# A two-layer sequence kernel: the piece orders of four engines in the delta stage laid out anew

**Profiler page.** One profiled execution on the slowest core, in us unless ns is written; L12 is line 12 of the kernel. 1 busy time (PEld: TensorE's weight loads), 2 busy tenths in 40 slices (PEclk: granted clock), 3 DMA queues, 4 the chain that ended last, 5 costly groups with the idle time before them and its releaser, 6 DMA issues.

```text
span 2445.3 us, 51805 instructions
## 1 busy us (share of the span) xinstructions
PE 2191.9 (90%) x15089; PEld 1740.3 (71%) x15089; DVE 1690.1 (69%) x5026; ACT 1224.6 (50%) x3278; POOL 1260.9 (52%) x1802
## 2 busy tenths in 40 slices
PE   4888888888878569999999999999999999999997
PEld 4787787778777447777777777777767777776765
DVE  3688888887786126676766667676777767677774
ACT  3555555555553015555555555555555555555553
POOL 1545645655654144544545454554656565565653
PEclk9899999999999569999999999999999999999999
DMA  3000000000000410000000000000000000000000
GB/s 95 1 6 5 10 5 5 9 5 5 7 8 5 154 36 1 1 0 0 0 0 0 0 0 0 0 0 5 10 13 9 13 9 13 13 9 13 9 13 9
DMA packets 28454, 30.40 MB, mean 12 GB/s; under 512 B 5353, under 2 KB 27207, under 8 KB 28359
## 3 DMA queue, kind: packets, MB, share of 16 engines
q1 hardware_dynamic: 26632, 28.88, 3.6%
q10 hardware_dynamic: 1728, 0.26, 0.1%
HBM read 20.75 MB, written 8.39 MB: 12 GB/s over the span
## 4 chain that ended last, share of the span: by engine, by line
PE 56%; issue 3%; POOL 2%; DVE 1%; POOLq 0%; DVEq 0%; ACT 0%
PE f_H L1322 13%; PE f_H L1334 7%; PE f_F L1228 7%; PE f_F L1229 7%; PE f_O L1280 5%; PE f_T L1264 5%; PE f_S L1253 4%; PE f_H L1289 3%; PE f_F L1238 2%; PE f_H L1325 1%; POOL f_rstd L1727 1%; PE f_H L1302 1%; DVE f_x L1439 1%; PE f_H L1296 1%; PE f_H L1309 1%
## 5 line engine op out<-in xcount | busy, mean ns | idle before, releaser
L1322 PE MATMUL f_H<-f_zT,r_w 128*128 128x128 f32 x2560 | 331.7, 283 | 2.5 <-ACT f_gel L1607 1.2
L1322 PEld LDWEIGHTS f_H<-f_zT,r_w 128*128 128x128 f32 x2560 | 302.2, 193 | 25.1 <-issue 10.6
L1667 POOL TENSOR_TENSOR f_rot<-f_rc,f_rs 128x512 f32<-128x512 f32 x128 | 163.0, 1274 | 224.9 <-DVE f_rs L1399 222.0
L1579 ACT ACTIVATE f_E<-f_masked,f_nmax 128x256 f32<-128x256 f32 x512 | 255.4, 503 | 40.8 <-DVE f_nmax L1412 39.4
L1412 DVE CUSTOM_DVE_ANT_0 f_masked<-r_mask,f_S 128x256 f32<-128x256 f32 x512 | 189.3, 416 | 124.5 <-PE f_S L1253 121.7
L1432 DVE COPY f_ET<-f_T 128x512 f32<-128x512 f32 x256 | 174.9, 683 | 75.2 <-PE f_T L1264 75.1
L1661 POOL TENSOR_TENSOR f_rn<-f_rf,r_nhalf 128x8 f32<-128x8 f32 x128 | 213.9, 1671 | 10.7
L1228 PE MATMUL f_F<-r_wqkv,f_xT 128*128 128x512 f32 x384 | 200.0, 603 | 0.7 <-ACT f_xT L1540 0.5
L1229 PE MATMUL f_F<-r_wqkv,f_xT 128*128 128x512 f32 x384 | 198.3, 598 | 0.0
L1425 DVE TENSOR_SCALAR f_E<-f_E,f_rsum 128x256 f32<-128x256 f32 x512 | 189.5, 412 | 9.1
L1334 PE MATMUL f_H<-r_w,r_uT 128*128 128x256 f32 x768 | 176.5, 379 | 0.7 <-ACT f_gel L1611 0.5
(11 more groups left out here) (231 smaller groups left out, 5387.9 us busy)
## 6 DMA issues: line engine op xcount, KB each, us to landing
x_norm<-r_X SPq DMA_DIRECT2D x32, 128.0 KB, 1.7
f_xn<-x_norm SPq DMA_DIRECT2D x32, 128.0 KB, 2.0
out_dram<-f_y SPq DMA_DIRECT2D x32, 128.0 KB, 1.7
r_X<-in_x_dram SPq DMA_DIRECT2D x2, 1792.0 KB, 11.4
r_wqkv<-in_wqkv_dram SPq DMA_DIRECT2D x1, 3072.0 KB
r_w<-in_w_dram SPq DMA_DIRECT2D x2, 1364.0 KB, 11.6
r_rope<-in_rope_dram SPq DMA_DIRECT2D x1, 2048.0 KB
r_w<-in_w_dram SPq DMA_DIRECT2D x2, 640.0 KB
```

The lines of the kernel that those rows point to most:

```text
L1322: mm = pe.matmul(bank[:, i * W:(i + 1) * W], w1[:, l, k, cols], zT[:, k, :], start=(k == 0), stop=(k == 1))
L1579: e = act.activation(E[g % 2][:, j, :], masked[g % 2][:, j, :], ACT.Exp, scale=-1.0, bias=nmax[:, h:h + 1], accum_out=psum_e[:, h:h + 1])
```

**Old kernel.**

| what | before |
|---|---|
| median of 3 runs | 2452.28 us (2448.37 to 2452.88) |
| profiled execution, its own time / its span | 2447.05 us / 2445.3 us |
| mean granted clock of TensorE | 0.966 |
| PE busy over the span | 2191.9 us (90%) |
| DVE busy over the span | 1690.1 us (69%) |
| ACT busy over the span | 1224.6 us (50%) |
| POOL busy over the span | 1260.9 us (52%) |

**Task.**

```python
q = silu(short_conv(hidden_states @ Wq, conv_q))
k = silu(short_conv(hidden_states @ Wk, conv_k))
v = silu(short_conv(hidden_states @ Wv, conv_v))
mix_inp = silu(short_conv(hidden_states @ Wmix, conv_mix))
q = silu(q)
k = silu(k)
...
beta = jax.nn.sigmoid(hidden_states @ Wb)
...
o_d, S = delta_rule_chunkwise(q_d, k_d, v_d, beta_d)
...
gamma = jax.nn.sigmoid(hidden_states @ Wdec)
...
ema_out, ema_state = ema_rule(v_d, gamma_d)
...
mix = jax.nn.sigmoid(mix_inp + mix_bias)
o = (1.0 - mix[..., None]) * o_d + mix[..., None] * ema_out
o = rms_norm(o, rms_w)
out = o.reshape(b, l, H * dv) @ Wo
```

**Patch.** The four strings are replaced. Each engine's new string has as many letters of each kind as the old one, so each engine executes the same pieces with the same waits, in another interleaving. The n-th D, E, P or F of a string is the n-th yield of that generator on that engine.

```diff
--- before.py
+++ after.py
@@ -373,10 +373,10 @@
-        ORDER_PE = "DEDEEDDPPPDDPEDEPDEDDPDDPDDFDDDFDDEEDDEFDFDFDEDFD"
-        ORDER_DVE = "EFFFDFFDFDEDFEDDEDFDEDDDFEDFDDEDFFDDDFEDDDFEDDFDE"
-        ORDER_ACT = "DDEDPDPFEDPDFEEPDDPFDDFFEDDFFFEFDDF"
-        ORDER_POOL = "PDDDDPDDEDFDFDDFDDFEF"
+        ORDER_PE = "EDDEEDEEPDDPDPEDPPDPDDDDPDDFEDDEDFDDEDEDFDDFDFDFD"
+        ORDER_DVE = "EFEFFFDFDFDEDFEDDEDDFDDEEFDDFDDDFFDDEFDDEDDFEDDFD"
+        ORDER_ACT = "DEDEDPDFPDFPDEEPDDPFDEFDFEDFDFDFFDF"
+        ORDER_POOL = "DPDDDEDFDDDFDPDEDDFFF"
         def bank_for_projections(own, others, w, use):
 
             return freed_pair(own, w, use) if use else freed_pair(others, w - 1, 0)
```

**Predicted.** Neither TensorE nor VectorE is full in the delta stage, so only waits move: 1.8 - 0.5 = 1.3 us a step, 18 us over about 14 steps, some 16 us after fill and drain. Predicted 2436 us, 8 in 10 between 2416 and 2458.

**Effect.** New time over old: 0.9892, so faster.

| | before | after |
|---|---|---|
| median | 2450.51 us (2448.37 to 2452.88, 4 runs) | 2424.56 us (2423.7 to 2425.64, 4 runs) |
| ratio to before | | 0.9892, 95% interval 0.988 to 0.9905 |
| span of the profiled execution | 2445.3 us | 2422.3 us |
| first r to fifteenth r | 649.1 us | 619.9 us |

The kernel became about 26 us faster; the two profiled executions lie 23.0 us apart. The attention layers behind the delta stage are as they were: from the start of the sixteenth pair's first r to the end of the span it is 1650.9 us before and 1652.9 us after. So the gain lies in the steps of the delta stage.

A forecast was written before the change was run, and what follows sets the result against it.

The forecast's parts named there:

- the give-back: Mid-step on TensorE's chain: tanh ahead of the first projection frees its banks some 2 us later, costing 0.5 us a step.
- the loss at the fill: At the delta stage's fill and drain: a little is lost, leaving some 16 us of the 18 us gain.
- r follows the last doubling about 1.8 us earlier: At the step's seam: with X written before the last doublings, r directly follows the last doubling, about 1.8 us earlier.
- VectorE writes X in a stretch where it had idle time: Before the last doublings: VectorE's idle time there takes the write of X, so r comes about 1.8 us earlier.
- 1.3 us a step net: Each full delta-stage step: 1.8 us gained at the seam less 0.5 us given back, over about 14 steps 18 us.
- its step of 44.8 us: Delta stage before the change: about 44.8 us a step, 681 us over some 15.2 steps, leaving TensorE about 6 us idle.

**Why the prediction was right in its direction, and which of its steps failed.**

The prediction was 2436 us, between 2416 and 2458; the kernel took 2424.56 us against 2450.51 us. It forecast about 16 us gained and about 26 were. That the total lay well inside the range is in part luck: the give-back that it counted had the wrong sign, some 10 us over 14 steps, and the loss at the fill was put some 4 us too low, so that two errors partly cancel.

**Main cause.** In the old order GpSimd computed the roots of the layer norm between its two last long pieces of a step. VectorE's write of X, the layer norm's result, waited for them. VectorE's r, which TensorE's second state product needs, came behind X, and TensorE waited 1.52 us for r. GpSimd's timeline before, ahead of the r that starts at 439.64 us:

```profile
433.73 1.64 POOL L970 TENSOR_TENSOR a_R<-a_LT,a_tables 128x256 f32<-128x256 f32 x2 [1.33 <-ACT a_LT L866]
435.45 1.44 POOL L975 TENSOR_TENSOR a_R<-r_ident,a_R 128x256 f32<-128x256 f32 x2
...
438.16 0.60 POOL L1006 TENSOR_TENSOR a_rstd<-a_ve,r_nhalf 128x1 f32<-128x1 f32 x1
```

From 433.73 us GpSimd works without a pause until the second root is done at 438.76 us, and X and r follow. The new order computes the roots ahead of both long pieces. With VectorE's X behind the last doubling in the new order, the root's place alone decides between 2423.0 us (early) and 2474.5 us (late). With only the later half of the new lists on the old kernel, an early root and an early X give 2435.9 us, and both put back give 2471.3 us. So the gain needs the early root.

The table of stretches shows how. With X last in the new order, the last product comes 17.0 us behind the gate transpose, with the root early or late, against 17.8 us in the old kernel. With the root late, r nevertheless comes 20.65 us behind the gate transpose, no earlier than the 20.16 us of the old kernel; with the root early it comes after 19.29 us. A late root hides what the other letters bring forward. How much it cost in the old order by itself is not shown: there VectorE waited for it 7.5 us in all, in 15 waits, and the old order with its root alone moved was not run.

The early root isn't all of the gain: the later half of the lists, root included, gave 14.7 us, and the first half 11.4 us more on top, but nothing measurable by itself (ratio 0.9987, 0.9971 to 1.0004). By itself the first half shortened only the stretch from r to the gate transpose, by 0.67 us a step. On top of the later half it shortened that stretch by 0.25 us, the one up to the last product by 0.41 us and the gap before r by 0.39 us. By itself it left both as they were, 17.80 and 2.36 us. The late root of the old kernel may be what held the gap there; that was not tested.

**"r follows the last doubling about 1.8 us earlier."** This was measured as told: the gap from TensorE's last doubling product to r fell from 2.36 to 0.56 us a step, 25 us over 14 steps. It fits the whole gain so well that it looks like the proof. It is not. With X alone put back between doubling and r, the gap is 2.26 us again and the kernel takes 2423.0 us, the same as with the small gap. The stretch ahead of the last product is 0.74 us shorter then and the one behind r 0.85 us, which pays for the gap.

**"VectorE writes X in a stretch where it had idle time."** This step failed. VectorE's idle time in that stretch was a wait for ScalarE's result, 2.03 us in the timeline of VectorE after:

```profile
429.89 0.42 DVE L714 TENSOR_TENSOR a_PT<-a_FB,a_tables 128x256 f32<-128x256 f32 x1 [2.03 <-ACT a_LT L866]
```

X stands behind that wait, ahead of the last G (VectorE's input to the last doubling product), so TensorE waits 0.76 us for G. Moving X behind the doubling shortened the stretch up to the last product from 17.77 to 17.03 us. The writes cost about the same in either place. Moving X was worth nothing, 2424.6 us with X early and 2423.0 us with X last; moving the root was worth 51.5 us.

**"0.5 us a step is given back, because the tanh holds up the first projection's banks."** The sign was wrong. (The tanh is the one over the averages, which ScalarE now takes ahead of reading the first projection.) The stretch from r to the gate transpose became shorter, 26.20 to 25.95 us, and with the swap on ScalarE undone it was 27.76 us and the kernel 2444.4 us. The tanh feeds VectorE's next long piece, which then waits 1.52 us for it. In the steps whose stretch was not lengthened (11 of 14 before, 9 of 14 after) it fell from 25.7 to 25.1 us; the others, 3 before and 5 after, run partly at a lowered clock and took back more than half of that.

**"A little less at the fill and drain", some 2 us.** Mis-sized: the first r came at 120.3 us instead of 114.6, a loss of 5.7 us. It belongs to the first half of the lists, since with the later half alone it came at 114.6 and with the first half alone at 121.2. In the fill of the kernel after, ScalarE stood 7.02 us for the taps with the projection behind it, and TensorE stood 6.68 us for that projection, in the timelines of ScalarE and TensorE:

```profile
43.09 1.06 ACT L831 ACTIVATE a_th<-a_conv 128x1024 f32<-128x1024 f32 x1 [7.02 <-DVE a_conv L648]
...
47.52 1.22 PE L480 MATMUL a_FC<-a_xT,a_wgate 128*128 128x128 f32 x4 [6.68 <-ACT a_gth L810]
48.53 3.62 PE L467 MATMUL a_FB<-a_xT,a_wA 128*128 128x128 f32 x16
```

That wait is in the trace, but it did not set the first r: with the swap undone the first r came only 1.8 us earlier. What else the first half delays there stays open.

**The sum of the two profiled executions.** Fill +5.7 us; the 14 steps -29.2 us (gap -25.3, r to gate transpose -3.4, the rest -0.5); the last step before the drain -1.4 us; behind it +1.9 us. Together -23.0 us. The prediction's 1.3 us a step net was 2.1 us; its step of 44.8 us is 46.4 us over these 14 steps, because the last step ahead of the drain, which took 30.7 us, was in its mean.

**What to carry to other kernels.**

When engines pass small results in a ring, look at what stands ahead of the small operation in its own engine's queue: two roots of 0.6 us each behind 3 us of independent work held back r and with it the step, though their engine was half idle. A gap that closes by just the measured gain is not yet its cause. Put back one piece at a time; here moving the piece that stood in the gap was worth nothing, and moving the root that it waits for was worth 51.5 us in the new order, part of it by a clock that fell. And before work is moved into an engine's idle time, see on which side of that wait it will stand.

**What the runs showed of the hardware.**

**The clock often falls behind a wait of TensorE of 2.5 us.** The seam is the stretch from the last doubling product to the products behind the first r. In the one profiled execution of each kernel, the 13 steps from the second to the fourteenth r were counted by TensorE's longest wait at the seam and by whether the granted clock fell to its lower level within 3 us of r. With waits of 2.50 to 2.72 us it fell in 11 of 13 steps of the changed kernel with X and root last, and in 13 of 13 of the later half with both last. With waits of 1.42 to 1.56 us it fell in 3 of 13 steps of the kernel before, in 2 of 13 with the first half alone, and in 3 of the 7 such steps of the changed kernel with X last. With waits of at most 0.90 us it fell there in none of 45: the other 6 steps of that kernel, and 13 each of the kernel after, of the later half alone, and of the one with ScalarE's projection first. The lower rate shows in the fill of the kernel after: behind the wait of 6.68 us sixteen products of L467 took 3.62 us, at a granted clock of 0.50. In a full step at full clock:

```profile
443.11 1.95 PE L467 MATMUL a_FB<-a_xT,a_wA 128*128 128x128 f32 x16
```

The two levels are 1.2 and 2.4 GHz. A stretch of the kernel after at full clock, and the like stretch of another step with a mean of 0.83, in the windows view:

```profile
253.00:278.00 25.00, 23.24 (x196) 22.09 (x196) 24.70 (x56) 17.51 (x53) 9.39 (x15) 1.00 0.01 2
296.00:326.00 30.00, 28.10 (x201) 26.82 (x200) 25.48 (x57) 17.93 (x53) 10.62 (x17) 0.83 0.02 5
```

So the clock also falls later in a step, without a long wait at the seam: in the kernel after it did so in 5 of the 13 steps, 4.6 us or more behind r. What sets it off there was not found. The Trainium skill, "TensorE: Matmul & The Clock Gate", section "What's actually happening", says that a monitor sets the share of clock pulses by how busy the engine has been recently. The counts behind the long waits agree with it.

**VectorE's taps take about twice as long beside GpSimd's two-input pieces.** In the timeline of the kernel after, four taps of L648 take 3.23 us at 434.14, 0.81 us each, while GpSimd is in its long two-input pieces (L970 and L975, 433.44 to 437.09). Later in the same step, with GpSimd idle, four take 1.65 us, 0.41 us each:

```profile
433.44 1.89 POOL L970 TENSOR_TENSOR a_R<-a_LT,a_tables 128x256 f32<-128x256 f32 x2
435.41 1.68 POOL L975 TENSOR_TENSOR a_R<-r_ident,a_R 128x256 f32<-128x256 f32 x2
...
442.37 1.65 DVE L648 SCALAR_TENSOR_TENSOR a_conv<-a_pre,a_cw,a_conv 128x256 f32<-128x256 f32 x4
```

The Trainium skill, "GPSIMD Engine Reference", section "8. Key points", says that GpSimd shares its SBUF interfaces with VectorE and contends with VectorE instructions that have two SBUF inputs, as these taps do. The trace agrees. The second r stands behind the four slow taps in the new order and comes 3.5 us behind the first. At the rate of the later taps the four would take 1.58 us less, by an estimate from these rows, and TensorE waits 0.85 us for that r. So the contention accounts for this wait.
